# Routing of the second expert layer: six chunks routed inside the last bodies of the local attention

### What does this kernel compute?

```python
x = x + gated_attention(layernorm(x))
x = x + ffn(layernorm(x))
x = x + local_attention(layernorm(x))   # 16 heads of 8, a window of 7 keys, softmax, projection
x = x + ffn(layernorm(x))

def ffn(x):                              # T = 4096 tokens, 8 experts, F = 512
    base = silu(x @ base_w1) @ base_w2
    probs = softmax(x @ router_w)
    top_w, top_i = top_k(probs, 2)
    top_w = top_w / sum(top_w)
    moe = sum over the two experts of top_w * (silu(x @ exp_w1[e]) @ exp_w2[e])
    return base + moe
```

### Which lines change?

For chunks 0 to 5 of the second expert layer, the router's steps are placed inside bodies 4 to 7 of the local attention (ROUTED = 4): statistics of a pair of chunks at the end of VectorE's bodies 4, 5 and 6, the scales on GpSimd after them, normalising, turning, logits in bodies 5 to 7, picks in bodies 5 and 6, places in bodies 6 and 7. GpSimd scatters a quarter of the first pair in body 6 and the rest of that pair in body 7, 16 of the 64 scatters. Chunks 6 and 7 and the pick of the third pair are routed during the first base tiles of the expert layer, as the first expert layer does it with its last chunk. The router in the local attention turns its chunks in banks 1 and 2 of PSUM (free after the last projections) by turns. No arithmetic is added or removed.

```diff
--- before.py
+++ after.py
@@ -134,8 +134,8 @@
 class Router:
 
 
-    def __init__(self, rd, env, sems, bank):
-        self.rd, self.env, self.sems = rd, env, sems
+    def __init__(self, rd, env, sems, bank, banks=1):
+        self.rd, self.env, self.sems, self.banks = rd, env, sems, banks
         self.turned = bank.bitcast(fp16)
         self.psR = bank[:, 0:T * NE]
 
@@ -277,8 +277,8 @@
     def turn(self, pe, c):
         xs, ident16 = self.env["xs"], self.env["ident16"]
         pe.wait_ge(self.sems["split"], self.chunks(c + 1))
-        if c:
-            pe.wait_ge(self.sems["logits_ready"], self.chunks(c))
+        if c >= self.banks:
+            pe.wait_ge(self.sems["logits_ready"], self.chunks(c - self.banks + 1))
         for t in range(T):
             for h in range(2):
                 at = (t * 2 + h) * D
@@ -759,7 +759,7 @@
         return Stage(run_sync, run_gpsimd, run_scalar, run_vector, run_tensor, (layer_done.sem, layer_done.at(NSTEP - 1, 1)))
 
 
-def window_attention(nc, X, routed_rows, consts, keep, bank, landed):
+def window_attention(nc, X, routed_rows, consts, keep, bank, landed, routers, placed):
 
     mhalf, eps = routed_rows.mhalf, routed_rows.eps
     ident, head_sum, head_copy, edge = (consts[k] for k in ("ident", "head_sum", "head_copy", "edge"))
@@ -833,6 +833,11 @@
             for n in range(BATCH):
                 body(n)
 
+        ROUTED = BATCH - PAIRS
+
+        def pair(m):
+            return range(2 * m, 2 * m + 2)
+
         def has(n, ahead):
 
             return not isinstance(n, int) or n + ahead < BATCH
@@ -886,6 +891,18 @@
 
                 pool.tensor_tensor(chunk(n).rearrange("p (t d) -> p t d", t=T), chunk(n).rearrange("p (t d) -> p t d", t=T),
                                    bo[:].unsqueeze(1).to_broadcast([P, T, D]), ALU.add).then_inc(biased.sem, 1)
+                if n == BATCH - 2:
+                    routers[0].scatter(pool, own, 0, 0, (0,))
+                if ROUTED <= n < BATCH - 1:
+                    for c in pair(n - ROUTED):
+                        routers[c % 2].find_scales(pool, own, c)
+                own.settle()
+                if n == BATCH - 1:
+                    routers[0].scatter(pool, own, 0, 0, (1,))
+                    routers[0].find_scales(pool, own, BATCH - 2)
+                    routers[0].scatter(pool, own, 0, 1, (0,))
+                    routers[0].find_scales(pool, own, BATCH - 1)
+                    routers[0].scatter(pool, own, 0, 1, (1,))
 
             pool.memset(kT[:, 0:HALF], 0.0).then_inc(edges, 1)
             pool.memset(kT[:, HALF + SEQ:], 0.0).then_inc(edges, 1)
@@ -893,6 +910,7 @@
             pool.memset(vT[:].rearrange("p (n k) -> p n k", n=BATCH)[:, :, HALF + SEQ:], 0.0).then_inc(edges, 1)
             norm(0)
             norm(1)
+            routers[0].mark_first(pool, own)
             pool.wait_ge(edges, 4)
             last_products(0)
             norm(2)
@@ -943,6 +961,10 @@
                 take_high(n)
                 if has(n, 2):
                     copy_projected(n + 2, (1, 2))
+                if n > ROUTED:
+                    for c in pair(n - ROUTED - 1):
+                        routers[c % 2].normalise(act, c)
+                        routers[c % 2].take_high(act, c)
                 if has(n, 1):
                     copy_scores(n + 1)
                 if has(n, 3):
@@ -952,6 +974,11 @@
                     exponentiate(n + 1)
                 if has(n, 3):
                     copy_projected(n + 3, (0,))
+                if n > ROUTED:
+                    for c in pair(n - ROUTED - 1):
+                        routers[c % 2].copy_turned(act, c)
+                    for c in pair(n - ROUTED - 1):
+                        routers[c % 2].copy_logits(act, c)
 
             normalise(0)
             copy_turned(0)
@@ -1029,6 +1056,11 @@
                 weigh(n, range(0, 4))
                 if has(n, 3):
                     take_stats(n + 3)
+                if n >= ROUTED + 2:
+                    routers[0].place(dve, own, n - ROUTED - 2, bank[1])
+                if n > ROUTED:
+                    for c in pair(n - ROUTED - 1):
+                        routers[c % 2].take_low(dve, c)
                 weigh(n, range(4, WIN))
                 if has(n, 1):
                     take_top(n + 1)
@@ -1038,6 +1070,20 @@
                     divide(n + 1)
                 if has(n, 2):
                     products(n + 2, range(3, OWN))
+                if n == ROUTED:
+                    routers[0].start(dve, own)
+                if ROUTED <= n < BATCH - 1:
+                    for c in pair(n - ROUTED):
+                        routers[c % 2].take_stats(dve, own, c)
+                if ROUTED < n < BATCH - 1:
+                    pick(n - ROUTED - 1)
+                if n == BATCH - 1:
+                    routers[0].take_stats(dve, own, n - 1)
+                own.settle()
+
+            def pick(m):
+                routers[0].pick(dve, own, m, 0)
+                routers[0].pick(dve, own, m, 1)
 
             take_stats(0)
             take_stats(1)
@@ -1049,6 +1095,9 @@
             products(1, range(0, OWN))
             steps(dve, body)
             add_output(BATCH - 1)
+            dve.wait_ge(layer_done.sem, layer_done.at(BATCH - 1, 1))
+            routers[0].take_stats(dve, own, BATCH - 1)
+            own.settle()
 
         def run_tensor(pe):
             def turn(n, low=None):
@@ -1129,6 +1178,8 @@
                 spread_heads(n, (0, 1, 2, 3))
                 if has(n, 1):
                     score(n + 1, (2, 3, 4, 5))
+                if n >= ROUTED + 2:
+                    routers[0].count(pe, n - ROUTED - 2, bank[1])
                 spread_heads(n, (4,))
                 if has(n, 1):
                     score(n + 1, (6,))
@@ -1140,9 +1191,19 @@
                 reduce(n, (1,))
                 if has(n, 3):
                     turn(n + 3, n)
+                if n > ROUTED:
+                    for c in pair(n - ROUTED - 1):
+                        if n == ROUTED + 1 and c % 2 == 0:
+                            pe.wait_ge(proj_read.sem, proj_read.at(BATCH - 1, 3))
+                        if n > ROUTED + 1 and c % 2 == 0:
+                            pe.wait_ge(placed, PAIRS + n - ROUTED - 1)
+                        routers[c % 2].turn(pe, c)
                 reduce(n, (2, 3, 4))
                 if has(n, 3):
                     project(n + 3)
+                if n > ROUTED:
+                    for c in pair(n - ROUTED - 1):
+                        routers[c % 2].route(pe, c)
 
             turn(0)
             project(0)
@@ -1468,6 +1529,7 @@
         bank = [psum[:, k * 512:(k + 1) * 512] for k in range(8)]
         wide = [psum[:, k * 1024:(k + 1) * 1024] for k in range(4)]
         routers = [Router(rd, everything, sems, bank[7]) for rd in range(2)]
+        window_routers = [Router(1, everything, sems, bank[1 + k], 2) for k in range(2)]
         with nc.sbuf_tensor("staged_w1", [P, NETS * F], fp32) as staged_w1, \
              nc.sbuf_tensor("staged_w2", [P, NETS * F], fp32) as staged_w2:
             preparation = Preparation(ctx, nc, everything, staged_w1, staged_w2, xs)
@@ -1478,8 +1540,8 @@
         rows = sb("rows", [P, SLOTS, TOPK, T, D])
         routed_rows = RoutedRows(X, yt_d, gate, mhalf, eps, rows)
         everything = locals()
-        window = window_attention(nc, X, routed_rows, everything, ctx, bank, experts0.done)
-        experts1 = experts(nc, 1, 0, everything, sems, preparation, routers[1], ctx, bank, wide, window.done)
+        window = window_attention(nc, X, routed_rows, everything, ctx, bank, experts0.done, window_routers, sems["placed"])
+        experts1 = experts(nc, 1, BATCH - 2, everything, sems, preparation, routers[1], ctx, bank, wide, window.done)
         result = store_result(nc, everything, out, ctx, experts1.done)
 
         block = ctx.enter_context(nc.Block())
@@ -1668,15 +1730,10 @@
         def run_gpsimd(pool):
             own = Own(pool, s_pool)
 
-            if first == 0:
-                router.mark_first(pool, own)
-                for c in range(BATCH):
-                    router.find_scales(pool, own, c)
-                for m in range(PAIRS):
-                    router.scatter(pool, own, m, 0)
-                    if m:
-                        router.scatter(pool, own, m - 1, 1)
-                router.scatter(pool, own, PAIRS - 1, 1)
+            if rd:
+                for m in range(1, PAIRS):
+                    for r in range(TOPK):
+                        router.scatter(pool, own, m, r)
             else:
                 router.scatter(pool, own, PAIRS - 2, 1)
                 router.scatter(pool, own, PAIRS - 1, 0)
@@ -1704,31 +1761,33 @@
                 act.wait_ge(s_diff, rd + 1)
                 act.activation(lead[:], lead[:], ACT.Tanh, scale=scal[:, 5:6]).then_inc(s_tanh, 1)
 
-            if first == 0:
-                for c in range(2):
```

(90 more changed lines are left out.)

### What does the profiler show before the change?

The page is one execution under the profiler, slowest core; times in us unless marked ns, Lnnn a source line. Parts: engine busy times, 40 slices in busy tenths (PEclk is TensorE's granted clock), DMA queues, the critical chain, the costliest instruction groups (busy, mean ns, idle before and its releaser), DMA issues.

```text
span 853.8 us, 17029 instructions
## 1 busy us (share of the span) xinstructions
PE 666.6 (78%) x5854; PEld 491.2 (58%) x5854; DVE 562.0 (66%) x1222; ACT 442.0 (52%) x605; POOL 442.3 (52%) x548
## 2 busy tenths in 40 slices
PE   2987989887759999994899999882374049999990
PEld 0434545445659999992355555561364039999990
DVE  4678778775846666665588898555673026666667
ACT  1445667765547777773332222006564027777784
POOL 4941448766743666653133444314577725666640
PEclk9989999999889999997799999985578569999996
DMA  6900000001321333315000000000031122333237
GB/s 195 295 10 0 1 12 26 26 26 33 99 63 57 91 94 88 92 54 136 25 25 1 1 1 1 0 1 1 26 101 54 50 71 60 90 91 95 79 109 219
DMA packets 69215, 53.33 MB, mean 62 GB/s; under 512 B 8656, under 2 KB 62672, under 8 KB 68880
## 3 DMA queue, kind: packets, MB, share of 16 engines
q1 hardware_dynamic: 54064, 29.95, 13.6%
q0 software_dynamic: 9088, 18.70, 6.6%
q10 hardware_dynamic: 5984, 3.61, 1.4%
HBM read 29.47 MB, written 24.87 MB: 64 GB/s over the span
## 4 chain that ended last, share of the span: by engine, by line
PE 56%; DVE 15%; POOL 13%; issue 6%; ACT 6%; DMA 3%; SPq 0%; POOLq 0%; DVEq 0%; ACTq 0%
PE psum L1894 15%; PE psum L1876 12%; POOL xg L185 10%; PE psum L735 5%; PE psum L719 4%; PE psum L1078 4%; PE psum L1069 3%; PE psum L1120 2%; DVE X L108 2%; PE psum L1880 2%; PE psum L1859 2%; DVE win_mix L1018 2%; ACT xf L253 2%; ACT win_xn L908 1%; DVE amax_net L1275 1%
## 5 line engine op out<-in xcount | busy, mean ns | idle before, releaser
L1687 POOL DMA_INDIRECT yt<-ffn_ys,ffn_xg x156 | 149.3, 957 | 117.2 <-DVE ffn_ys L1827 93.4
L1695 ACT ACTIVATE psum<-psum,scal 128x1024 f32<-128x1024 f32 x110 | 119.7, 1088 | 138.2 <-PE psum L1880 80.7
L1894 PE MATMUL psum<-W,ffn_hh 128*128 (+1 forms) x1760 | 165.7, 220 | 1.9 <-DVE ffn_hl L1813 1.9
L1894 PE MATMUL psum<-W,ffn_hl 128*128 (+1 forms) x880 | 158.1, 219 | 0.0
L1813 DVE SCALAR_TENSOR_TENSOR ffn_hl<-psum,scal,ffn_hh 128x1024 f16<-128x1024 f32 x110 | 141.2, 1283 | 22.9 <-ACT ffn_hh L1701 17.2
L185 POOL DMA_INDIRECT xg<-xs,slots x128 | 127.9, 999 | 46.8 <-issue 33.4
L1894 PEld LDWEIGHTS psum<-W,ffn_hh 128*128 128x128 f16 x1760 | 144.3, 98 | 7.6 <-DVE ffn_hl L1813 2.3
L1701 ACT ACTIVATE ffn_hh<-psum,scal 128x1024 f16<-128x1024 f32 x110 | 122.5, 1113 | 3.5
L1876 PE MATMUL psum<-ffn_xT,W 128*128 128x256 f16 x936 | 115.3, 273 | 0.2
L1876 PEld LDWEIGHTS psum<-ffn_xT,W 128*128 x936 | 85.7, 98 | 12.0 <-issue 1.4
L1894 PEld LDWEIGHTS psum<-W,ffn_hl 128*128 128x128 f16 x880 | 86.1, 98 | 0.0
(11 more groups left out here) (214 smaller groups left out, 1119.8 us busy)
## 6 DMA issues: line engine op xcount, KB each, us to landing
ffn_xg<-xg SPq DMA_DIRECT2D x78, 129.0 KB
rows<-yt SPq DMA_DIRECT2D x32, 256.0 KB, 4.5
staged_w<-in_exp_w SPq DMA_DIRECT2D x16, 256.0 KB, 5.4
yt<-ffn_ys,ffn_xg POOLq DMA_INDIRECT x156
xg<-filler SPq DMA_DIRECT2D x16, 129.0 KB
X<-in_x SPq DMA_DIRECT2D x8, 256.0 KB, 4.8
xg<-xs,slots POOLq DMA_INDIRECT x128, 2.3
out<-X ACTq DMA_DIRECT2D x8, 256.0 KB, 4.1
```

Source lines behind the costliest of these rows:

```text
L1687: pool.indirect_dma_start(out=yt_d, out_offset=bass.IndirectOffsetOnAxis(ap=xg[:, k % LOADS, t, 2 * D:].bitcast(u32), axis=0), in_=ys[:, k ...
L1695: act.activation(psH[i % 2][:], psH[i % 2][:], ACT.Silu, scale=scal[:, 3:4]).then_inc(silued, 1)
L1894: last = pe.matmul(psY[i % 2][:, t * D:(t + 1) * D], h[:, i % RING, rows], w, start=(c == 0 and k == 0), stop=(c == FC - 1 and k == 2))
```

### How long did it take before?

| | before |
|---|---|
| median of 3 runs | 855.36 us (849.7 to 856.65) |
| profiled execution | 855.88 us, span 853.8 us |
| TensorE / VectorE busy | 666.6 us (78%) / 562.0 us (66%) |
| ScalarE / GpSimd busy | 442.0 us (52%) / 442.3 us (52%) |
| chain that ended last, by engine | PE 56%, DVE 15%, POOL 13%, issue 6%, ACT 6%, DMA 3% |
| scatters to `xg` in the chain (L185) | 10% of the span |

### What happened to the run time?

The edit saved 3.0% of the run time.

| | before | after |
|---|---|---|
| median | 855.95 us (849.7 to 856.65, 4 runs) | 829.56 us (822.98 to 830.46, 4 runs) |
| span of the profiled execution | 853.8 us | 827.3 us |
| granted TensorE clock over the span | 0.895 | 0.921 |
| DVE / POOL busy | 562.0 / 442.3 us | 562.5 / 444.2 us |

The ratio of after to before is 0.9696, with a 95% interval from 0.9655 to 0.9736. The work is the same; the time fell by 26.4 us.

The account below looks back on a forecast made before the run. The prediction took GpSimd's last scatter as the bound: it ends at 664 us instead of 689.3, a gain of 25, less 1 for waits, so 24 off the 855.95 us before; forecast 831 us, range 822 to 842.

Parts of the forecast that it names:

- GpSimd's work from its start in body 7: After GpSimd's last pair sum and additions, about 583 us: 60 scatters, 77 us, and two finds, about 4 us, ending at 664.
- The forecast gain of 24 us: At the last scatter: it ends 25 us earlier, less 1 us for waits between engines.
- the end of its last scatter, 664: On GpSimd, before the expert tiles: the last scatter ends at 664 us, not 689.3, a gain of 25.
- waits between engines: Allowance on the 25 us gain of the last scatter: 1 us taken off, leaving 24.
- The cost in the bodies: VectorE, bodies 4 to 7: added statistics and picks delay the next body; some 12 us, body 7 about 3 more.
- a pair's pick and place: Routing steps added on VectorE in the local attention: estimated at 3 us for the pick and 1.2 for the place.
- the places and low parts of body 6: VectorE in mid-body: they fall mostly into its idle time, 7.8 of 20 us in body 6.
- The rival on the other side: Bodies 5 to 7: VectorE stalls some 10 us each, delaying GpSimd's start; about 860 us; chance of slower 0.02.

### Why was the prediction right?

Forecast were 831 us (822 to 842), with a chance of 0.94 for faster by over 1%; measured were 829.56 us, 26.4 less than before.

**The main cause.** The last of GpSimd's 64 scatters sets when the expert tiles of the second layer can start, and it now starts at 661.6 us instead of 689.3. The first expert tile moved from 694.9 to 667.1 us, by 27.8, and the span of the profiled execution fell by 26.5. The tiles of the base net, which TensorE works off meanwhile, start at least 32 us earlier too. That the scatters count and not they was shown from both sides. With the routing inside the attention but all scatters behind it the kernel took 840.6 us, 11.0 longer, with base tiles that started as early as in the changed kernel. With the base tiles held back by 16.7 us it took 829.07 us, no longer than the 829.56 of the changed kernel. The gain thus has two parts: 14 to 15 us because the routing of the first pairs no longer stands between the attention and the first scatter (first scatter at 592.1 instead of 608.0 us with that alone), and 11 us because four scatters went out in idle time of GpSimd in body 6 and the others from 580.4 us on, 7.6 us before the end of the attention.

**GpSimd's work from its start in body 7.** Forecast were a start at 583 us, 60 scatters at 1.28 us and two finds of scales at 2 us each, 81 us, and no wait for the later pairs. Measured: from 580.4 to 662.6 us, 82.2 us, without a wait for another engine; a find, with the index copy behind it, put 2.5 us between two scatters. The start was 2.6 us earlier than forecast: 1.4 us is that the profiled execution came to body 4 that much earlier, and the rest is mostly that the bodies grew less than forecast.

The forecast gain of 24 us was 2.4 too small by terms that partly cancel, and its closeness owes something to that. The earlier start gave 2.6 more and the longer list took 1.2. The forecast set the end of its last scatter, 664, against 689.3 us, where the last scatter of the kernel before starts; it ends at 690.3, so 1.0 us of gain was left out by a misread row. And 1 us was taken off for waits between engines, which did not come; 1.3 us were lost instead behind the scatters, where the forecast had nothing.

**The cost in the bodies.** The forecast was 2.5, 5, 4 and 3 us for bodies 4 to 7, together 14.5, because statistics and picks at the end of VectorE's body stand in front of the next body's low part. Measured: 1.6, 4.4, 4.3 and 2.6, together 12.9. For body 4 the forecast took no waiting off, while VectorE had waited 0.7 us there before. The estimates for a pair's pick and place, 3 and 1.2 us, were met: 3.0, and 1.15 in body 6. That the place in the order costs was shown for the statistics by moving them alone to mid-body: the kernel took 823.96 us, 5.6 less, and the last scatter started 5.2 us earlier. Body 5 became 1.7 us shorter and body 6 4.0; body 4 became 0.6 longer. The picks were not moved, so their share is only read from the trace.

**What the forecast did not see.** For body 6 the sum was close to the truth, by two terms that it lacked and that nearly cancel. TensorE had done the next chunk's first scores while VectorE was at statistics and picks, so VectorE's first weighing began 1.4 us after the low part instead of 3.6: 2.2 us came back. Against this, the wait of 4.2 us on TensorE was followed by the lower clock: from there to its count for the places TensorE took 8.0 us, and 5.7 us at full clock, with the statistics in mid-body: some 2.4 us were lost. That body 6 came within 0.3 us of its forecast is in part luck. The forecast put the places and low parts of body 6 down as mostly free in idle time; between the start of the low part and the last step of the softmax body 6 grew by 0.4 us, and by 0.2 with both terms taken off, so they were.

**The rival on the other side,** VectorE standing still in mid-body for some 10 us in each of bodies 5 to 7, until scales, normalising and high part are done, did not come. In body 5 VectorE waited 0.8 us for a high part. In bodies 6 and 7 the high parts were there when it came, since the statistics go before the picks and GpSimd and ScalarE work under them.

**After the scatters** the expert tiles took 160.2 us instead of 158.9 in the profiled executions. The first 20 us had a granted clock of 0.86, 0.92 before; in the profiled executions of the three kernels that were tried besides (scatters all behind the attention, base tiles held back, statistics in mid-body) the stretch took 159.6 to 159.8 us. What makes this 1 us was not tried.

### What carries over to other kernels?

When one engine's serial list (here 64 scatters at 1.28 us) gates a phase, count from the time of its first item and the number left after the earlier phase's end; what other engines do earlier or later counts nothing as long as they are through before that list is (16.7 us more in front of the base tiles cost nothing here). Work moved into a software pipeline costs where it stands in front of the step that the next body waits for, and little where the engine idles anyway: the statistics at the end of the bodies cost 5.6 us more than in the middle. A stall handed on to TensorE can cost twice, in time and in the clock that follows, and moving work to the middle can cause such a stall too, as in body 4.

### What was not expected of the hardware?

TensorE's clock fell inside the local attention, whose earlier bodies run at full clock (1.00 from 440 to 540 us in the kernel before). The changed kernel shows a granted clock of 1.00 (2.4 GHz) from 500 to 540 us; in body 6, after TensorE had stood still for 4.22 us, single matmuls ran at the lower level of 1.2 GHz and the mean over the body was 0.80. With the statistics in mid-body the standstill was 1.87 us and the mean 0.98. The kernel before had 0.93 over that body: at its border two score matmuls took 1.76 us after a wait of 2.26, and 1.02 in the changed kernel after one of 0.76. The Trainium skill, TensorE: Matmul & The Clock Gate, section "What's actually happening", says that the throttled state is the default and that activity releases it; the trace agrees, with 0.50 in every stretch in which TensorE does nothing.

VectorE's small instructions became several times longer beside GpSimd's additions. Timeline of VectorE after, the second place, in body 7 (two additions on GpSimd, L882 and L892, run from 577.66 to 578.93 and from 578.88 to 580.19 us):

```profile
577.82 1.25 DVE L239 TENSOR_TENSOR tmp<-hot,row 128x128 f32<-128x128 f32 x1
579.11 0.29 DVE L241 TENSOR_REDUCE slot<-tmp 128x16 f32<-128x128 f32 x1
579.43 0.80 DVE L243 CAST slots<-slot 128x16 uint32<-128x16 f32 x1
```

In body 6 the same two took 0.28 and 0.17 us. Here both end within 0.15 us after an addition on GpSimd ends (579.07 after 578.93, 580.23 after 580.19), 1.6 us lost together, while the reduction between them kept its 0.29 us. With the statistics in mid-body the same product beside the same addition again took 1.25 us. A weighing product of VectorE with one input in PSUM (L1045, at 576.03 us) took its usual 0.69 us beside such an addition. That the additions are the cause is read from these times; no run moved them. The Trainium skill, GPSIMD Engine Reference, section "8. Key points", says that GpSimd shares its SBUF interfaces with VectorE, with contention for VectorE's instructions in a 2-port mode or with two SBUF inputs. That agrees with the placing product, which has two inputs in SBUF, and with the weighing product, which has one; which mode the cast ran in, the trace does not tell.
